# Binary 3x3 convolution block: who issues the opening's loads, and where the last six passed channels live

**Profiler page.** How to read it: one execution, slowest core, us unless ns; L and a number is a source line. 1 busy time by engine, 2 the same in 40 slices (tenths; PEclk the granted TensorE clock), 3 DMA queues, 4 the chain that set the end, 5 groups by cost and what they waited for, 6 DMA issues and landing times. The chain is left out here.

```text
span 500.1 us, 6751 instructions
## 1 busy us (share of the span) xinstructions
PE 460.5 (92%) x2628; PEld 254.5 (51%) x2628; DVE 450.2 (90%) x361; ACT 422.1 (84%) x227; POOL 134.6 (27%) x131
## 2 busy tenths in 40 slices
PE   5979799999999999999999999999999999999570
PEld 2445355555555555555555555555555555555330
DVE  4758789999989999999999999999999999899474
ACT  2488969999798989979889989989899989888954
POOL 1011042333322322233332322233332233134220
PEclk9999899999999999999999999999999999999977
DMA  7999999999999999999999999999999999999997
GB/s 304 424 422 424 427 424 428 414 389 408 431 429 420 407 405 409 418 429 378 433 425 399 424 429 389 431 424 425 420 407 427 426 411 427 425 425 425 428 427 323
DMA packets 24428, 206.84 MB, mean 414 GB/s; under 512 B 3296, under 2 KB 3296, under 8 KB 12512
## 3 DMA queue, kind: packets, MB, share of 16 engines
q1 hardware_dynamic: 12352, 103.95, 50.9%
q0 software_dynamic: 7168, 51.38, 24.5%
q10 hardware_dynamic: 4896, 51.38, 24.3%
HBM read 103.95 MB, written 102.76 MB: 413 GB/s over the span
## 5 line engine op out<-in xcount | busy, mean ns | idle before, releaser
L454 PE MATMUL conv<-packed,signs 128*128 128x392 f16 x2304 | 413.1, 335 | 21.6 <-DVE packed L316 11.4
L454 PEld LDWEIGHTS conv<-packed,signs 128*128 128x128 f16 x2304 | 222.5, 98 | 201.5 <-issue 37.3
L633 POOL TENSOR_SCALAR main<-main,t 128x1568 f32<-128x1568 f32 x58 | 94.9, 1636 | 285.0 <-DVE packed L316 279.3
L331 DVE SCALAR_TENSOR_TENSOR main<-conv,t,main 128x1568 f32<-128x1568 f32 x64 | 118.2, 1848 | 5.7 <-PE conv L464 5.2
L323 DVE SCALAR_TENSOR_TENSOR main<-low_conv,t,main 128x1568 f32<-128x1568 f16 x64 | 117.9, 1843 | 4.0 <-ACT low_conv L526 4.0
L526 ACT ACTIVATE low_conv<-conv 128x1568 f16<-128x1568 f32 x64 | 94.1, 1470 | 28.0 <-PE conv L454 27.8
L568 ACT ACTIVATE high<-main,t 128x3136 f32<-128x3136 f32 x32 | 93.1, 2908 | 15.3 <-DVE main L338 15.3
L590 ACT ACTIVATE main<-main,t 128x3136 f32<-128x3136 f32 x30 | 87.0, 2900 | 2.9 <-DVE main L338 2.2
L316 DVE TENSOR_TENSOR packed<-upper,lower 128x1680 f16<-128x1680 f16 x64 | 66.2, 1034 | 7.6 <-issue 0.9
L338 DVE TENSOR_SCALAR main<-main,t 128x3136 f32<-128x3136 f32 (+1 forms) x37 | 67.6, 1828 | 1.4
L534 ACT ACTIVATE upper<-main,t 128x1624 f16<-128x1624 f32 x31 | 50.9, 1641 | 19.3 <-DMA main<-x 18.9
(11 more groups left out here) (43 smaller groups left out, 20.5 us busy)
## 6 DMA issues: line engine op xcount, KB each, us to landing
main<-x SPq DMA_DIRECT2D x31, 1568.0 KB, 13.2
out<-main ACTq DMA_DIRECT2D x30, 1568.0 KB, 12.6
pass<-x SPq DMA_DIRECT2D x32, 784.0 KB, 13.1
main<-x SPq DMA_DIRECT2D x32, 784.0 KB, 10.1
out<-high POOLq DMA_DIRECT2D x32, 784.0 KB, 8.6
out<-pass POOLq DMA_DIRECT2D x32, 784.0 KB, 11.6
out<-main ACTq DMA_DIRECT2D x4, 784.0 KB, 5.2
main<-w SPq DMA_DIRECT2D x2, 576.0 KB, 8.5
```

The costliest lines, as they stand in the source:

```text
L331: nc.vector.scalar_tensor_tensor(out=x_up, in0=bank_view(buffers(k, n)[0]), scalar=gain[:, k:k + 1], in1=x_up, op0=ALU.mult, op1=ALU.add). ...
L454: ins = nc.tensor.matmul(conv[b][:, chunk * BANK:chunk * BANK + CHUNK], signs[k][:, tap * P:(tap + 1) * P], window[:, :, 0:SIDE], start=(t ...
L633: return nc.gpsimd.tensor_scalar(part, part, high[:, 1:2], low[:, 1:2], ALU.min, ALU.max)
```

**Starting point.**

| | us |
|---|---|
| median of 3 runs | 503.52 |
| profiled execution, its own time | 501.85 |
| its span in the profile | 500.1 |

**Task.**

```python
x_act, x_idle = x[:, :128], x[:, 128:]            # x is (32, 256, 56, 56) fp32
out = hardtanh(bn(conv3x3(sign(x_act), sign(w1))) + x_act)
x_idle = x_idle + move0_bias
out = channel_shuffle(concat(out, x_idle))        # interleaves the two groups of 128
x_act2, x_idle2 = out[:, :128], out[:, 128:]
out = hardtanh(bn(conv3x3(sign(x_act2), sign(w2))) + x_act2)
out = channel_shuffle(concat(out, x_idle2 + move1_bias))
```

**Change tried.** SyncE gives all eight main loads in the opening (the eighth after the weights' signs have been taken, since the weights lie in its slot), with the parameters' load moved behind that of the first half of image 0. ScalarE itself issues the mixed loads of images 0 to 2, each right after it moved the tile out. The passed channels of images 26 to 31 no longer use the six passed slots: they go as two halves into the main slots of images 24, 25 and 26, which no later image uses, and so wait for those images' stores. The passed load of image 7 moves from turn 3 to turn 2.

```diff
-AHEAD_AT_START = 5
+MIXES_AT_START = 3
 PASS_AT_START = 4
+LATE = 6
+def late_slot(n):
+    late = n - (IMAGES - LATE)
+    return None if late < 0 else (IMAGES - MAIN_SLOTS + late // 2, late % 2)
-PASS_LOADS = {1: (4, 5), 2: (6,), 3: (7, 8), 4: (9,), ...
+PASS_LOADS = {1: (4, 5), 2: (6, 7), 3: (8,), 4: (9,), ...
+        def pass_place(n):
+            if late_slot(n):
+                home, half = late_slot(n)
+                return rows(main[home % MAIN_SLOTS], half * HROWS, HROWS), late_in[n], late_out[n], 0
+            slot, turn = n % PASS_SLOTS, n // PASS_SLOTS
+            return pass_tile[slot][:, :], pass_in[slot], pass_out[slot], turn
 # SyncE
-            sp.dma_start(par[:, :], params).then_inc(s_par, 16)
             def load_pass(n):
+                tile, loaded, stored, turn = pass_place(n)
+                if late_slot(n):
+                    home = late_slot(n)[0]
+                    sp.wait_ge(main_out[home % MAIN_SLOTS], home // MAIN_SLOTS * 16 + 16)
+                elif turn:
+                    sp.wait_ge(stored, turn * 16)
...
             sp.dma_start(main[0][:, 0:split], first[:, :, 0:split]).then_inc(s_first, 16)
+            sp.dma_start(par[:, :], params).then_inc(s_par, 16)
...
-            for c in range(2, AHEAD_AT_START):
+            for c in range(2, MAIN_SLOTS):
+                if c == MAIN_SLOTS - 1:
+                    sp.wait_ge(s_signs[0], 1)
+                    sp.wait_ge(s_signs[1], 1)
                 load_act(0, c, reused=False)
-                load_pass(c - 2)
-            load_pass(PASS_AT_START - 1)
+                if c - 2 < PASS_AT_START:
+                    load_pass(c - 2)
...
-                if leaving is not None:
+                if leaving is not None and leaving >= MIXES_AT_START:
                     load_mix(it, c - 1)
                 for n in PASS_LOADS.get(c, ()):
                     load_pass(n)
-                ahead = c + AHEAD_AT_START - 1 if c < MAIN_SLOTS - AHEAD else c + AHEAD
...
+                ahead = c + AHEAD
+                if image(it, ahead) is not None and ahead >= MAIN_SLOTS:
+                    load_act(it, ahead)
 # ScalarE
                     nc.scalar.activation(high_tile[slot][:, :], ..., bias=high_add).then_inc(moved, 1)
+                    if leaving < MIXES_AT_START:
+                        act_engine.wait_ge(moved, leaving + 1)
+                        act_engine.dma_start(main[leaving][1::2, :], mixed_channels(leaving)).then_inc(mix_in[leaving], 16)
```

More of the change, by code:

```diff
@@ L108, in high_slot @@
     return c % HIGH_SLOTS, it * (MAIN_SLOTS // HIGH_SLOTS) + c // HIGH_SLOTS
-PASS_LOADS = {1: (4, 5), 2: (6,), 3: (7, 8), 4: (9,), 5: (10,), 7: (11,), 8: (12,), 10: (13,), 11: (14,),
+def late_slot(n):
+    late = n - (IMAGES - LATE)
+    return None if late < 0 else (IMAGES - MAIN_SLOTS + late // 2, late % 2)
+PASS_LOADS = {1: (4, 5), 2: (6, 7), 3: (8,), 4: (9,), 5: (10,), 7: (11,), 8: (12,), 10: (13,), 11: (14,),
     13: (15,), 15: (16,), 16: (17,), 18: (18,), 19: (19,), 21: (20,), 23: (21,), 24: (22,), 26: (23,),
@@ L182, in binary_block @@
         pass_out = [sem(f"pass_out{s}") for s in range(PASS_SLOTS)]
+        late_in = {n: sem(f"late_in{n}") for n in range(IMAGES - LATE, IMAGES)}
+        late_out = {n: sem(f"late_out{n}") for n in range(IMAGES - LATE, IMAGES)}
         s_lanes0 = sem("s_lanes0")
@@ L209, in chunk_view, with mixed_channels @@
             return ap.rearrange("p (c n) -> p c n", n=CHUNK)
+        def mixed_channels(n):
+            return x[n:n + 1, P:P + HALF, :].rearrange("o i q -> (o i) q")
         block = ctx.enter_context(nc.Block())
@@ L225, in load_pass @@
             def load_pass(n):
-                slot, turn = n % PASS_SLOTS, n // PASS_SLOTS
-                if turn:
-                    sp.wait_ge(pass_out[slot], turn * 16)
+                tile, loaded, stored, turn = pass_place(n)
[4 more added lines that the diff above has]
+                    sp.wait_ge(stored, turn * 16)
                 src = x[n:n + 1, P + HALF:2 * P, :].rearrange("o i (h q) -> (o i h) q", h=2)
-                sp.dma_start(pass_tile[slot][:, :], src).then_inc(pass_in[slot], 16)
+                sp.dma_start(tile, src).then_inc(loaded, 16)
             def load_mix(it, c):
[L234 to L238, removed]
+                n, slot = image(it, c), main_slot(it, c)[0]
+                sp.wait_ge(moved, n + 1)
+                sp.dma_start(main[slot][1::2, :], mixed_channels(n)).then_inc(mix_in[slot], 16)
             first = x[0:1, 0:P, :].rearrange("o (a i) q -> (o i) a q", a=2)
@@ L270, in _ @@
             for s in range(PASS_SLOTS):
-                sp.wait_ge(pass_out[s], 16 * len(range(s, IMAGES, PASS_SLOTS)))
+                sp.wait_ge(pass_out[s], 16 * len(range(s, IMAGES - LATE, PASS_SLOTS)))
+            for n in late_out:
+                sp.wait_ge(late_out[n], 16)
             for s in range(MAIN_SLOTS):
@@ L577, in _ @@
                 for n in PASS_ADDS.get(c, ()):
[L578 to L581, removed]
+                    tile, loaded, _, turn = pass_place(n)
+                    act_engine.wait_ge(loaded, turn * 16 + 16)
+                    nc.scalar.activation(tile, tile, ACT.Identity, bias=pass_add).then_inc(pass_added, 1)
                 done = image(it, c - 4)
@@ L638, in store_high, with store_pass @@
                 pool.dma_start(dst, high_tile[slot][1::2, :]).then_inc(high_out[slot], 16)
-            def store_pass(n, slot):
+            def store_pass(n):
+                tile, _, stored, _ = pass_place(n)
                 dst = out[n:n + 1, :, 3, :].rearrange("o i (h q) -> (o i) h q", h=2)
-                pool.dma_start(dst, pass_tile[slot][:, :]).then_inc(pass_out[slot], 16)
+                pool.dma_start(dst, tile).then_inc(stored, 16)
             def clip_upper(n):
@@ L669, in _ @@
                     pool.wait_ge(pass_added, n + 1)
-                    store_pass(n, n % PASS_SLOTS)
+                    store_pass(n)
 def kernel(x, L0_conv_w1, L0_conv_w2, L0_conv_bn1_gamma, L0_conv_bn1_beta, L0_conv_bn1_mean, L0_conv_bn1_var,
```

**Outcome.** Run time went up by 0.89%.

| kernel | median us | range, runs | ratio to before, 95% interval |
|---|---|---|---|
| before | 503.94 | 501.93 to 506.66, 8 | |
| changed | 508.41 | 507.17 to 510.66, 8 | 1.0089 [1.0058, 1.0120] |

What follows compares the result with a forecast made beforehand. The prediction took the sixteen DMA engines as the bound (206.84 MB at 425 GB/s, 486.7 us of the 500.1 us span). Its sum was 503.5 - 1.7 + 0.5, about 502.3 us, range 498.5 to 505.8 us.

Steps and rivals of the forecast that it cites:

- DMA transfers set the pace from 5 us on: Whole kernel: sixteen DMA engines busy nine tenths or more except in the first and last slices, 486.7 of 500.1 us.
- early main loads reorder transfers more than they add any: Opening: from 5 us the queue of loads is never empty, so three more early main loads got no term of their own.
- mixed loads on ScalarE's queue free VectorE of its wait of 2.87 us for image 1: Before 54.77 us: this wait goes; with 0.4 us from the first half image, 3.3 us of compute, half counted, about 1.7 us.
- late passed loads which wait for stores cost 0.5 us: Tail: six late loads wait for stores of images 24 to 26; 0 to 2 us on the path, taken as 0.5 us.
- The strongest way to slower: Around 430 us: SyncE stalls on stores, DMA partly empty, last mixed load 5 us later behind two passed loads; about 508.8 us.

**Why the prediction was wrong.**

The main cause of the slower time is the order in SyncE's queue. The change gives main loads 5 to 7 in the opening, ahead of the passed loads 4 to 6 that ScalarE adds a bias to in turn 3. They landed late (the first was given at 18.43 us and landed at 62.8 us), ScalarE stood still for 7.6 us, and TensorE for 6.65 us behind it. With the opening's order undone (and with it passed load 7 back in turn 3) and all else of the change kept, the kernel took 502.19 us instead of 508.41. With load 7 left in turn 2, the eight main loads still early, but passed loads 4 and 5 ahead of them and the add of load 6 a turn later, it took 502.43 us. The same move of the add in the kernel of 502.19 us gave 502.54 us. With the opening's order undone but ScalarE held for 7.3 us at the same place, it took 509.41 us. Of the three loads the last, load 6, ended the standstill: it was given at about the same time as before (44.87 us, before 43.71 us), but behind main loads 6 and 7, and landed at 70.3 us instead of 58.5.

Point by point:

- The forecast said that DMA transfers set the pace from 5 us on and that early main loads reorder transfers more than they add any. For the kernel before that is so, with DMA engines busy nine tenths or more in every slice but the first and last. The step that failed is the one drawn from it, that the DMA engines stay full in the changed kernel too and that reordering has no cost. The sum had a zero for the opening's order, and it measures +6.2 us (508.41 less 502.19, and 507.23 less 501.00 where the late loads are undone), while the DMA engines' busy share fell to 0.71 from 90 to 95 us. The forecast asked whether the queue is ever empty and not who waits for the load that is now last in it.
- The forecast said that mixed loads on ScalarE's queue free VectorE of its wait of 2.87 us for image 1 and gain about 1.7 us with the parameters' load moved. The wait went: VectorE read that load at 52.79 us without idling. The mixed loads by ScalarE, with the parameters' load moved and the rest undone, took 501.00 us against 503.87 for the kernel before (ratio 0.9949 [0.9924, 0.9973]), so it gained 2.9 us. The forecast's 1.7 us lies within the interval, 1.4 to 3.8 us. In that run SyncE also gave passed loads 4 and 5 and main load 5 by 15.5 us instead of from 30.60 us on, as it no longer waits for ScalarE in those turns; the two gains weren't told apart. Its DMA engines also moved 162 GB/s in the first 5 us, against 123 before, which is by estimate worth 0.5 us.
- The forecast said that late passed loads which wait for stores cost 0.5 us. The medians say 1.2 us in both pairs of kernels (508.41 and 507.23, 502.19 and 501.00), and the ratios to the kernel before nothing and 0.6 us, all within the noise: small, as forecast, and not settled.
- The three figures, -2.9, +1.2 and +6.2 us, are steps from one kernel to the next, so that they add up to the measured 4.5 us is no check of them. What does check the largest is that it came out as 6.2 us with the late loads and without.
- The strongest way to slower was named with 508.8 us, near what came, but for another reason: SyncE held by stores around 430 us and the DMA engines partly empty there. In the changed kernel they moved 424 to 425 GB/s between 420 and 440 us. The closeness of that time is luck.

The forecast also missed how the loss lives on. After turn 3 the stores that ScalarE feeds come late, and the DMA engines moved 290 GB/s from 75 to 80 us and 250 GB/s from 90 to 95 us, against 430 and 415 in the kernel with the passed loads ahead. A kernel that needs 487 us for its transfers (206.84 MB at 425 GB/s) out of about 500 has little room to make up such a hole. An estimate from the profiled executions goes a long way towards the loss. From 70 to 105 us the DMA engines moved 350 GB/s in the changed kernel and 428 GB/s with the opening's order undone. That is 2.7 MB less, or 6.4 us at 425 GB/s, and the medians are 6.2 us apart. With only the three adds one turn later TensorE had no standstill, yet the engines moved 378 GB/s in that stretch: 4.1 us by the same sum, and the kernel took 505.89 us, 3.7 us more than 502.19. With the passed loads ahead they moved 429 GB/s, and nothing was lost. With ScalarE held the sum gives less than was measured (359 GB/s, 5.7 us of the 7.2 us). So the transfers seem to carry most of the loss to the end, and the late stores seem to open the hole; no run had late stores and nothing else changed, so this part isn't shown.

The Trainium skill, "DMA: Bandwidth & Descriptors", section "Queues, rings and completion order", says that each DMA engine takes one queue's descriptors in ring order and goes round between the queues it has work for. The traces agree: passed load 4 in SyncE's queue behind three main loads took 44 us from issue to landing, and the same load given 12 us later on GpSimd's queue, where no other load stood ahead of it, took 13.1 us and was there in time for turn 3.

**What to carry to other kernels.**

When loads are given earlier on a queue that is already full, list what now stands behind them in that same queue, and ask for each which engine waits for it and when. Put loads in a queue in the order of their deadlines: here the eight early main loads cost nothing measurable once the loads with the nearer deadline stood ahead of them. A load that can't be given yet, because its slot is still in use, can't be put ahead; what stands before it in the queue delays it, and then its reader has to come later (here the add of load 6, a turn later, at no measurable cost). Moving a load to another queue is no cure by itself: look for what it then stands in front of. With passed loads 4 to 6 given by GpSimd the kernel took 505.23 us, as loads 4 and 5 then stood before the store that load 6 waits for.

**What the runs showed of the hardware that was not expected.**

- GpSimd's queue made its own store late: a store of 784 KB in GpSimd's queue, given at 34.98 us behind two passed loads given at 30.84 us, released its slot only by 57.66 us, 22.7 us later. The same store in the changed kernel, with no loads in that queue, landed 9.7 us after its issue.
- A standstill costs twice at TensorE. During its 6.65 us of idle time the granted clock fell to the lower of its two levels, 1.2 GHz, and it stayed there (0.50 of full speed) from 75 to 80 us. The four unpacking matmuls took 1.49 us instead of 0.83, and the thirty matmuls behind them 7.20 us, where thirty took 5.47 us in the kernel before: 2.4 us on top of the idle time. In the kernel with the passed loads ahead the clock stayed at 1.00 there. The Trainium skill, "TensorE: Matmul & The Clock Gate", section "Part 1: The HAM clock gate (the "warmup" mystery)", has the same two levels, 1.2 GHz when idle or cold and 2.4 GHz when busy; this trace agrees.
